# Second attention layer: probabilities turned by row halves around each scores group, weights of other matmuls in column halves, another order of slots

## The diff under test

The transposes of two heads become one turn_pair, whose weights are rows 64 to 111 and rows 0 to 63 of the probabilities in turn, each half into a bank of its own; one pair is turned right in front of the scores of the next four heads and one right behind them. ScalarE copies half by half. The projections of the queries, five of the eight of the keys, four of the six of the values, the output projection, the router and the rank take their weights in two halves of 64 columns, so that each becomes two matmuls over the same moving operand. The slots are ordered anew, with DVE's and ACT's programs to match, and two loads of expert weights at the end of the layer wait for the values' banks.

```diff
@@ ORDER_C
-    (1, "post", "va1", "dve"), (2, "own", "v11", "act"), (2, "post", "wo", "dve"), (2, "own", "v10", "act"),
-    (3, "pre", "k0", "dve"), (3, "own", "v12", "act"), (4, "pre", "k2", "dve"), (5, "post", "lnT", "act"),
-    (5, "pre", "k4", "dve"), (6, "pre", "k1", "act"), (6, "pre", "k3", "dve"), (8, "own", "r0", "act"),
-    (8, "post", "router", "dve"), (9, "pre", "k5", "act"), (9, "pre", "xT", "dve"), (10, "own", "va0", "dve"),
-    (11, "pre", "q0", "act"), (12, "pre", "v00", "dve"), (12, "pre", "v01", "act"), (13, "pre", "v02", "act"),
-    (13, "pre", "k7", "dve"), (14, "pre", "q1", "act"), (14, "post", "rank", "dve"), (15, "pre", "k6", "dve"),
-    (15, "own", "r1", "act"),
+    (0, "post", "va1", "dve"), (0, "own", "v11", "act"), (4, "pre", "k2", "act"), (4, "post", "wo", "dve"),
+    (5, "own", "r0", "act"), (6, "pre", "k0", "dve"), (7, "own", "v12", "act"), (8, "own", "va0", "dve"),
+    (8, "pre", "v01", "act"), (8, "pre", "xT", "dve"), (9, "post", "lnT", "act"), (9, "pre", "k6", "dve"),
+    (9, "pre", "k5", "act"), (10, "post", "router", "dve"), (10, "pre", "k1", "act"), (11, "pre", "k4", "dve"),
+    (11, "pre", "q0", "act"), (11, "pre", "k3", "dve"), (12, "pre", "v00", "act"), (12, "pre", "v02", "dve"),
+    (12, "own", "r1", "act"), (13, "post", "rank", "dve"), (13, "pre", "k7", "act"), (15, "own", "v10", "dve"),
+    (15, "pre", "q1", "act"),
@@ TensorE
+                def halves(out, of, moving, start=True, stop=True):
+                    for r in range(0, of.shape[1], 64):
+                        part = slice(r, min(r + 64, of.shape[1]))
+                        mm = pe.matmul(out[part, :], of[:, part], moving, start=start, stop=stop)
+                    return mm
-                def turn(i, n):
-                    wait_kept(pe, i, n - 1)
-                    pe.wait_ge(exped, H * i + n + 1)
+                def turn_pair(i, n):
+                    wait_kept(pe, i, n)
+                    pe.wait_ge(exped, H * i + n + 2)
                     for c in range(KC):
-                        mm = pe.transpose(pt_bank[n % 2][:, c * NQ:(c + 1) * NQ],
-                                          prob[:, n % RING, c * P:(c + 1) * P], ident[:NQ, :NQ])
-                    mm.then_inc(turned, 1)
+                        for m in range(2):
+                            for b, part in ((1, LOWER), (0, UPPER)):
+                                size = part.stop - part.start
+                                at = (m * KC + c) * size
+                                mm = pe.transpose(pt_bank[b][:, at:at + size], prob[part, (n + m) % RING, c * P:(c + 1) * P], ident[part, part])
+                                if c == KC - 1 and m == 1:
+                                    mm.then_inc(turned, 1)
...
-                                mm = pe.matmul(misc[:, a * NQ:(a + 1) * NQ], w["wq1"][:, c, p * P:(p + 1) * P], xT[:, c, :],
-                                               start=(c == 0), stop=(c == CC - 1))
+                                mm = halves(misc[:, a * NQ:(a + 1) * NQ], w["wq1"][:, c, p * P:(p + 1) * P], xT[:, c, :],
+                                           start=(c == 0), stop=(c == CC - 1))
...
+                        one = halves if p in (0, 1, 2, 4, 7) else pe.matmul
+                        mm = one(misc[:, :NK], w["wk1"][:, p * P:(p + 1) * P], ctxT[par][:], start=True, stop=True)
...
+                        one = halves if (half, c) in ((0, 1), (1, 0), (1, 1), (1, 2)) else pe.matmul
...
-                        mm = pe.matmul(misc[:NQ, :D], oT[par][:, c, :], w["wo1"][:, c, :], start=(c == 0), stop=(c == PAIRS - 1))
+                        mm = halves(misc[:NQ, :D], oT[par][:, c, :], w["wo1"][:, c, :], c == 0, c == PAIRS - 1)
...
                     for g in range(NT):
                         n = 4 * g
                         uses.run(hooks, i, n, par, first, last)
+                        turn_pair(i, n)
                         next_scores(i, par, g, last)
+                        turn_pair(i, n + 2)
                         uses.run(hooks, i, n + 1, par, first, last)
-                        turn(i, n)
-                        turn(i, n + 1)
                         uses.run(hooks, i, n + 2, par, first, last)
-                        turn(i, n + 2)
-                        turn(i, n + 3)
                         uses.run(hooks, i, n + 3, par, first, last)
@@ ScalarE
-                def keep_turned(i, n):
-                    act.wait_ge(turned, H * i + n + 1)
-                    room_in_pT(act, i, n)
-                    nc.scalar.copy(pT[:, (H * i + n) % PT_RING, :], pt_bank[n % 2][:, :KC * NQ]).then_inc(kept_act, 1)
+                def keep_turned(i, n, part):
+                    act.wait_ge(turned, H * i + n + (1 if part == LOWER else 2))
+                    room_in_pT(act, i, n + 1)
+                    size, at = part.stop - part.start, (H * i + n) % PT_RING
+                    to = pT[:, at:at + 2, :].rearrange("p m (c q) -> p m c q", c=KC)
+                    src = pt_bank[1 if part == LOWER else 0][:, :2 * KC * size].rearrange("p (m c q) -> p m c q", m=2, c=KC)
+                    nc.scalar.copy(to[:, :, :, part], src).then_inc(kept_act, 1)
...
+                        uses.run(hooks, i, n, par, first, last)
+                        keep_turned(i, n, LOWER)
+                        keep_turned(i, n, UPPER)
+                        uses.run(hooks, i, n + 1, par, first, last)
+                        keep_turned(i, n + 2, LOWER)
+                        keep_turned(i, n + 2, UPPER)
+                        uses.run(hooks, i, n + 2, par, first, last)
+                        next_exponentials(i, par, n, last)
+                        next_exponentials(i, par, n + 1, last)
+                        next_exponentials(i, par, n + 2, last)
+                        uses.run(hooks, i, n + 3, par, first, last)
                         tanhs(i, n, last)
-                        uses.run(hooks, i, n, par, first, last)
-                        next_exponentials(i, par, n, last)
...
                         next_exponentials(i, par, n + 3, last)
```

More of the change, by code:

```diff
@@ L1075, in layer1_phase @@
     PER = H // NG
-    DVE_KEEPS = ()
+    UPPER, LOWER = slice(0, P // 2), slice(P // 2, NQ)
     N_ROUTER = 11
@@ L1082, in loads @@
         return (j - par) * 8 + 16
-    def kept_by_dve(n):
-        return n % 4 in DVE_KEEPS
     def place(name):
@@ L1097, in layer1_phase @@
         assert place(one) < place(other)
[L1099 to L1103, removed]
     with ExitStack() as es:
@@ L1161, in layer1_phase @@
         scored, maxed, exped = sem("scored"), sem("maxed"), sem("exped")
-        turned, kept_dve, kept_act = sem("turned"), sem("kept_dve"), sem("kept_act")
+        turned, kept_act = sem("turned"), sem("kept_act")
         inverted, expanded = sem("inverted"), sem("expanded")
@@ L1175, in wait_kept @@
         def wait_kept(eng, i, n):
-            by_dve, by_act = kept(i, n)
-            wait(eng, kept_dve, by_dve)
-            wait(eng, kept_act, by_act)
+            wait(eng, kept_act, H * i + n)
         def freed(eng, j, name):
@@ L1227, in experts_up @@
                                      t["L1_ffn_W_up"][e:e + 16, c * P:(c + 1) * P, :].rearrange("e p f -> p e f")).then_inc(wup_in, 16)
+                values_of_half = [f"v1{c}" for c in range(KC)]
                 sp.wait_ge(scored, H * (NB - 1))
+                all_freed(sp, NB - 2, *values_of_half)
                 experts_up(0)
                 sp.wait_ge(scored, H * NB)
+                all_freed(sp, NB - 1, *values_of_half)
                 experts_up(1)
@@ L1319, in f @@
                         pe.wait_ge(ctx_in[par], loads(j, par))
-                        mm = pe.matmul(misc[:, :NK], w["wk1"][:, p * P:(p + 1) * P], ctxT[par][:], start=True, stop=True)
+                        one = halves if p in (0, 1, 2, 4, 7) else pe.matmul
+                        mm = one(misc[:, :NK], w["wk1"][:, p * P:(p + 1) * P], ctxT[par][:], start=True, stop=True)
                         left(mm, f"k{p}")
@@ L1328, in f @@
                         k, size = KEYS[c]
-                        mm = pe.matmul(misc[:size, :HALF], ctxT[par][:, k:k + size],
-                                       w["wv1"][:, half * HALF:(half + 1) * HALF], start=True, stop=True)
+                        one = halves if (half, c) in ((0, 1), (1, 0), (1, 1), (1, 2)) else pe.matmul
+                        mm = one(misc[:size, :HALF], ctxT[par][:, k:k + size], w["wv1"][:, half * HALF:(half + 1) * HALF],
+                                 start=True, stop=True)
                         left(mm, f"v{half}{c}")
@@ L1353, in router @@
                     for c in range(CC):
-                        mm = pe.matmul(misc[:NQ, :E], x1T[:, c, :], w["cenT"][:, c, :], start=(c == 0), stop=(c == CC - 1))
+                        mm = halves(misc[:NQ, :E], x1T[:, c, :], w["cenT"][:, c, :], c == 0, c == CC - 1)
                     left(mm, "router")
@@ L1361, in rank @@
```

(43 more changed lines are left out.)

## What the kernel has to compute

```python
# per sequence: q (112, 256), kv (375, 128), 16 heads of 64
qh = (q @ Wq).reshape(B, N, 16, 64).transpose(0, 2, 1, 3)
kh = (kv @ Wk).reshape(B, M, 16, 64).transpose(0, 2, 1, 3)
vh = (kv @ Wv).reshape(B, M, 16, 64).transpose(0, 2, 1, 3)
scores = jnp.einsum('bhnd,bhmd->bhnm', qh, kh) * 64 ** -0.5
attn = jax.nn.softmax(scores, axis=-1)
out = jnp.einsum('bhnm,bhmd->bhnd', attn, vh)
x = x + tanh(g) * (out.transpose(0, 2, 1, 3).reshape(B, N, 1024) @ Wo + bo)
# then: layer norm, x @ centroids.T, top 8 of 64 experts, sigmoid weights,
# and each token's 8 expert MLPs (a last stage that the change leaves alone)
```

## Baseline

| what | value |
|---|---|
| time, median of 3 runs (lowest, highest) | 2415.33 us (2413.86, 2416.33) |
| the profiled execution: its own time / span | within 2413.86 to 2416.33 us / 2413.2 us |
| TensorE (PE) busy, whole span | 2325.0 us, 96% |
| VectorE (DVE) / ScalarE (ACT) busy, whole span | 1545.2 us, 64% / 1543.3 us, 64% |
| stretch 1200 to 1900 us (second layer): PE busy | 699.20 of 700.00 us, granted clock 1.00 |
| the same stretch: DVE / ACT / DMA | 463.46 us / 425.56 us / share 0.15 |
| one sequence of the second layer, from the second queries projection (L1311) at 1493.45 us to the next one at 1529.01 us | 35.56 us, 32 sequences |

### Its profile

One profiled execution on the slowest core, in us unless ns is written; L12 is line 12 of the kernel. 1 busy time (PEld: TensorE's weight loads), 2 busy tenths in 40 slices (PEclk: granted clock), 3 DMA queues, 4 the chain that ended last, 5 costly groups with the idle time before them and its releaser, 6 DMA issues. The chain is left out here.

```text
span 2413.2 us, 62831 instructions
## 1 busy us (share of the span) xinstructions
PE 2325.0 (96%) x19918; PEld 1793.5 (74%) x19919; DVE 1545.2 (64%) x4805; ACT 1543.3 (64%) x4682; POOL 757.2 (31%) x1087
## 2 busy tenths in 40 slices
PE   7999999999999799999999999999999969999986
PEld 5787787877877466767677667676766759999975
DVE  4777777777776356666666666666666654444447
ACT  2777777777776356656666665665666637787770
POOL 2000000000000013423433433342343347777771
PEclk8999999999999999999999999999999989999998
DMA  5111111111110501111111111111111077777779
GB/s 164 37 48 48 38 48 45 45 48 38 48 46 13 168 12 54 54 36 45 54 48 34 54 52 29 54 54 30 51 54 42 29 208 225 230 229 229 216 271 378
DMA packets 156447, 217.46 MB, mean 90 GB/s; under 512 B 25273, under 2 KB 120555, under 8 KB 156179
## 3 DMA queue, kind: packets, MB, share of 16 engines
q1 hardware_dynamic: 125474, 147.26, 20.7%
q0 software_dynamic: 26544, 60.21, 7.5%
q10 hardware_dynamic: 4160, 6.55, 0.7%
HBM read 121.88 MB, written 100.42 MB: 92 GB/s over the span
## 5 line engine op out<-in xcount | busy, mean ns | idle before, releaser
L766 ACT ACTIVATE prob<-bank,nmax 112x375 f32<-112x375 f32 x512 | 291.8, 579 | 83.1 <-DVE nmax L844 79.1
L1456 ACT ACTIVATE wup<-bank,nmax 112x375 f32<-112x375 f32 x512 | 294.4, 585 | 67.7 <-DVE nmax L1560 66.4
L844 DVE TENSOR_REDUCE nmax<-bank 112x1 f32<-112x375 f32 x512 | 254.9, 540 | 68.1 <-PE bank L588 68.1
L1560 DVE TENSOR_REDUCE nmax<-bank 112x1 f32<-112x375 f32 x512 | 255.6, 541 | 29.9 <-PE bank L1257 28.7
L1884 POOL DMA_INDIRECT expert_rows<-rows,ids x248 | 237.3, 957 | 78.6 <-issue 55.6
L1462 ACT COPY pT<-bank 128x336 f32<-128x336 f32 x512 | 201.2, 450 | 58.3 <-PE bank L1264 54.2
L1020 POOL TENSOR_TENSOR stats<-stats,neg_half 112x1 f32<-112x1 f32 x64 | 35.2, 549 | 616.2 <-DVE stats L874 612.2
L1320 PE MATMUL bank<-wup,wk 128*128 128x375 f32 x512 | 207.7, 499 | 4.4 <-DVE wup L1633 3.5
L595 PE MATMUL bank<-ident,prob 112*128 112x112 f32 x1536 | 199.6, 263 | 6.6 <-ACT prob L766 1.3
L1264 PEld LDWEIGHTS bank<-ident,wup 112*128 112x128 f32 x1536 | 163.1, 142 | 56.7 <-issue 34.7
L1849 POOL TENSOR_TENSOR stats<-stats,neg_half 112x1 f32<-112x1 f32 x64 | 35.7, 558 | 538.2 <-DVE stats L1591 536.2
(11 more groups left out here) (293 smaller groups left out, 5228.3 us busy)
## 6 DMA issues: line engine op xcount, KB each, us to landing
xr<-expert_rows SPq DMA_DIRECT2D x274, 129.0 KB
wup<-expert_results SPq DMA_DIRECT2D x14, 1024.0 KB, 18.1
wdn<-expert_results SPq DMA_DIRECT2D x14, 1024.0 KB, 20.5
wdn<-in_L_ffn_W_down_dram SPq DMA_DIRECT2D x8, 1024.0 KB, 12.1
expert_rows<-nowhere SPq DMA_DIRECT2D x56, 129.0 KB, 2.8
x_and_h_in<-stage SPq DMA_DIRECT2D x32, 224.0 KB, 2.4
xt<-x_and_h_in SPq DMA_DIRECT2D x32, 224.0 KB, 3.7
context_turned<-ctxT SPq DMA_DIRECT2D x32, 187.5 KB, 2.2
```

What stands on the lines that cost most here:

```text
L766: nc.scalar.activation(prob[:, n % RING, :NK], s_bank[r][:NQ, :NK], ACT.Exp, bias=nmax[:, r:r + 1], accum_out=rsum[:, par, h:h + 1]).then_ ...
L844: nc.vector.tensor_reduce(nmax[:, r:r + 1], s_bank[r][:NQ, :NK], AX, ALU.max, negate=True).then_inc(maxed, 1)
L1456: nc.scalar.activation(prob[:, n % RING, :NK], s_bank[r][:NQ, :NK], ACT.Exp, bias=nmax[:, r:r + 1], accum_out=rsum[:, par, n:n + 1]).then_ ...
L1560: nc.vector.tensor_reduce(nmax[:, r:r + 1], s_bank[r][:NQ, :NK], AX, ALU.max, negate=True).then_inc(maxed, 1)
```

## Timing with the edit

The edit saved 2.2% of the run time.

The kernel after takes 2361.91 us (median of 4 runs, 2360.93 to 2364.14) where the kernel before takes 2415.40 us; the ratio is 0.9779 with a 95% interval of 0.9766 to 0.9793. That is 53.5 us less, or 1.67 us for each of the 32 sequences. The profiled execution took 2364.14 us, its span is 2362.4 us.

The account below looks back on a forecast made before the run. TensorE was taken to bound the second layer; column halves (0.5 us) and turning (0.7 us) give 1.2 us, less 0.1 us for waits, 1.1 us a sequence, 32 times 35 us: 2380 us, between 2325 and 2440 us.

Parts of the forecast that it names:

- That TensorE bounds the layer: Second layer: TensorE is busy 699.20 of 700 us, so only shortening its own stream shows, until a wait opens.
- The column halves were to save 0.5 us: Projections, router and rank: two 64-column halves run beside each other at 0.103 us a pair, saving about 0.5 us a sequence.
- the queries were to save 0.14 us a call: Query matmuls, now 0.112 us each: column halves save some 0.14 us a call, two calls a sequence.
- Keys, values and output projection: These matmuls stream 256 to 512 columns, so column halves were to save nearly nothing there.
- Router and rank: The two small products that pick the experts: column halves may save 0.2 us together.
- The largest term: Turning the probabilities in row halves: streaming alone would save 2.2 us a sequence; a third, 0.7 us, was taken.
- Switches between shapes stay about as many: TensorE's order of work: the number of switches between shapes was to stay about the same.
- New waits: Slots 1 to 3 now hold no side work behind the scores: 0.1 us taken off the 1.2 us saving.
- The way to the other side: Turning: the two row groups' weight loads don't overlap, a pair takes 1.2 us, total about 2545 us; slower had 0.22.

## Looking back

### Why the prediction came out right, and which terms were off

The forecast was 2380 us with a range of 2325 to 2440 us, and faster with 0.72. The measured 2361.91 us lies in the range and on the forecast side, but the gain is 53.5 us where 35 us were forecast. The mechanism of the forecast, row halves turned side by side on the engine that bounds the layer, is what happened. Its size was a guess of one third, and the miss stayed moderate because what it left out pulled both ways.

The main cause: TensorE streams a sequence of the second layer in 33.8 us instead of 35.6 us, because the probabilities are turned in two row groups side by side and this work stands next to the scores, which use weights of the same 64-row shape. Turning fell from 4.82 to 3.51 us and the scores from 5.82 to 5.28 us a sequence, 1.85 us together, 59 us over 32 sequences. With whole transposes put back in the new places the kernel took 2433.07 us, against 2418.99 us for the kernel before beside it. The column halves and the order of slots win nothing by the sum of the other kinds of work, but they keep these from growing: with column halves undone the gain shrank to 12 us of 2419 us, and with the row halves at the scores but the old order of slots and no column halves the kernel took 2506.38 us, 91 us more than before.

- That TensorE bounds the layer, and that only its stream counts, held: it is busy 99.5% of the steady part after, 699.20 of 700 us before.
- The column halves were to save 0.5 us a sequence in all. Undone in the new order they cost 1.36 us, and why it is so much more is in part open (below). Of the 0.5 us the queries were to save 0.14 us a call, 0.28 us a sequence; they saved 0.33 us.
- Keys, values and output projection were to change by nearly nothing. They rose by 0.45 us a sequence: at more changes of shape, and in places behind a bank that is emptied late. The values' product, which wasn't in the sum, fell by 0.30 us; its neighbours now have its shape. Turning the inverse sums and the normed inputs, not in the sum either, rose by 0.34 us.
- Router and rank were to save 0.2 us. They saved 0.04 us: the rank's matmuls 0.09 us, while what follows the router starts 0.61 us behind it instead of 0.56 us. In those 0.61 us TensorE waits 0.16 us for a bank, so the streaming did shrink by about 0.2 us and the wait took it back.
- The largest term missed by most: the turning was to save 0.7 us, a third of what streaming alone gives, because "each half still loads 128 columns of weights, and I can't see that a load is shorter than the 0.1 us of today's step". It saved 1.31 us. The step of 0.105 us in the kernel before was set by streaming 112 columns and hid how short the load is: with halves, steps in the same rows follow each other in 0.062 us, loads included, whether the two row groups alternate or are issued one behind the other. The Trainium skill, TensorE: Matmul & The Clock Gate, LDWEIGHTS (loading the stationary operand), gives a load as columns over 1.2 in ns, by which 128 columns come to an estimated 107 ns; the 62 ns measured stand against that for these float32 transposes.
- The scores were missing from the sum, and saved 0.54 us. "Switches between shapes stay about as many" is true as a count (11 before, 12 after), but the turns moved in between the scores and their changes of shape. The changes at the outer ends stay, and those between turns and scores don't arise: a group of scores falls from 1.45 to 1.32 us. A block of turns and scores costs 2.20 us from its first start to its end, only 0.75 us more than scores alone did, 0.375 us for a pair. That is nearly the 0.36 us of pure streaming.
- New waits were put at 0.1 us a sequence; one wait of 0.16 us is there, the one behind the router, for a bank that ScalarE empties.
- The way to the other side, that the loads of the two row groups don't overlap (2545 us), didn't occur: a pair takes 0.41 to 0.47 us, not 1.2 us. There was another way to a slower kernel, and it is real: row halves put into the old places took 2435.81 us, 17 us more than before, since each turn then changes the shape twice.

What the 0.09 us of a change consists of can be read from the weight loads (PEld) and ScalarE's copies (ACT). In the kernel before, behind a turn of whole heads, then behind the scores:

```profile
1486.10 1.53 PEld L1311 LDWEIGHTS bank<-wup,wq 128*128 128x128 f32 x13
1480.49 0.60 ACT L1491 COPY wup<-bank 128x448 f32<-128x448 f32 x1
1481.49 0.30 PEld L1320 LDWEIGHTS bank<-wup,wk 128*128 128x128 f32 x2 [0.54 <-ACT wup L1491]
```

The first load of the queries starts at 1486.10 us, 0.09 us ahead of its matmul at 1486.19 us, under the last transpose. The first load of the keys behind the scores starts at 1481.49 us, with its own matmul, though the bank had been emptied at 1481.09 us. So it isn't hidden: the first key matmul takes 0.58 us instead of 0.48 us. The scores pay as well, as 0.40 us pass from their last matmul's start to that of the load, where scores matmuls otherwise follow each other in 0.32 us. A change thus costs some 0.09 us in the group ahead of it and as much in the group behind it. It is so at all changes of shape, nearly 2000, from 1250 to 1850 us in the eight kernels: no first load starts more than 0.04 us ahead of its matmul. But a late bank does the same without a change. In the kernel without column halves, queries behind keys, both 128 columns wide:

```profile
1477.39 0.47 ACT L1480 COPY wup<-bank 128x375 f32<-128x375 f32 x1 [0.15 <-PE bank L1243]
1477.92 1.86 PEld L1243 LDWEIGHTS bank<-wup,wq 128*128 128x128 f32 x16 [0.53 <-ACT wup L1480]
```

The bank comes free at 1477.86 us, the load starts at 1477.92 us, and the queries cost 1.87 us instead of the 1.79 us of the kernel before. So in both cases the first weight load starts late and nothing covers it, and not every 0.09 us is a change of shape. How the 1.36 us of the undone column halves divide between the two was not measured. What holds the load back at a change of shape, the emptying of the array or something else, stays open.

### What to carry to other kernels

Where TensorE is busy all the time, read the costs from start to start and compare the same matmul next to different neighbours: a change of the weights' shape showed as 0.09 us in the neighbour too, and not only in the group that was changed. Where two groups of one shape show the same 0.09 us, look at when the bank of the second came free. Splitting a matmul of 112 rows with few moving columns into two row groups pays, but only if it is put next to work of the same shape; put in alone, this kernel became slower by 0.7%. And a move on the bound engine needs the others' order checked: turns moved one step away from the scores asked for exponentials too early, which cost 2.7 us a sequence.

### What the hardware showed that was not expected

- A load of 128 columns for a float32 transpose takes at most about 0.062 us (the distance of two steps in the same rows), while a query matmul with 128 columns of weights and 112 moving columns takes 0.112 us a step and falls to 0.097 us for two halves.
- Two row groups at once took 0.41 us for 12 transposes of 64 and 48 columns, 0.034 us each.
- At a change of shape the first weight load starts with its own matmul and not under the one before. The group behind it pays 0.09 us between 128x128 and 64x128 weights (keys 0.65 to 0.74 us), and the values' product some 0.08 us an end between 128x128 and 128x64 (2.47 to 2.31 us for the two ends).
- A kernel whose TensorE waited about 2.5 us a sequence (turns one step away from the scores) also had the granted clock at the 1.2 GHz level for a short stretch in three sequences of fifteen, which took 39.2 to 39.4 us instead of 37.73 us.
